# Feature maps of the key-sum loop: another form, another order, and the first chunk combined tile by tile

### What does this kernel compute?

```
h = _layernorm(x, axis=-1) * (1 + cb) + sb
x = x + gb * _L0_ffn_ref(h, ...)              # top 2 of 8 experts, weights cw
h = _layernorm(x, axis=-1) * (1 + ca) + sa
q = _split_heads(h @ wq.T, 16); k = ...; v = ...
qf = elu(q) + 1.0                             # = max(q, 0) + exp(min(q, 0))
kf = elu(k) + 1.0
k_sum = sum(kf, axis=-2)
kv = einsum('bhsd,bhse->bhde', kf, v)
```

### Which lines change?

ScalarE now reads the bank twice in sequence for a feature: it writes max(-x, 0), then in place exp of minus that. VectorE makes the feature in one instruction from the bank, max(x, 0) plus ScalarE's result. GpSimd makes no additions any more. Queries are projected, and their features made, ahead of keys and values. The gathers of chunk 1 are issued in two halves with chunk 0's reciprocal deviation between them; from then on a chunk's gathers come ahead of the reciprocal deviation of the chunk before it. Chunk 0 is combined tile by tile, each tile on its own semaphore.

```diff
+                def gather(c, tiles=range(TILES)):
                     if c >= YR:
                         g.wait_ge(x2_ready, c - YR + 1)
-                    for t in range(TILES):
+                    for t in tiles:
                         for r in range(2):
                             g.indirect_dma_start(yg[:, c % YR, t, r, :], None, d["xs"],
-                                                 bass.IndirectOffsetOnAxis(s["pos"][:, c, t, r:r + 1], 0)).then_inc(gathered[c % YR], 16)
+                                                 bass.IndirectOffsetOnAxis(s["pos"][:, c, t, r:r + 1], 0)).then_inc(gathered[c % YR] if c else first_gathered[t], 16)
+
+                def rstd_of(c):
+                    g.wait_ge(stats_ready, c + 1)
+                    nc.gpsimd.tensor_scalar(rstd[:], mv[:, :, 1], 1e-5, None, ALU.add).then_inc(rsum_ready, 1)
+                    g.wait_ge(rsum_ready, c + 1)
+                    nc.gpsimd.tensor_tensor(rstd[:], rstd[:], halfneg[:], ALU.pow).then_inc(rstd_ready, 1)
 
 ...
-                gather(1)
-                for step in range(-1, STEPS):
-                    c = step + 1
-                    if live(c):
-                        g.wait_ge(stats_ready, c + 1)
-                        nc.gpsimd.tensor_scalar(rstd[:], mv[:, :, 1], 1e-5, None, ALU.add).then_inc(rsum_ready, 1)
-                        g.wait_ge(rsum_ready, c + 1)
-                        nc.gpsimd.tensor_tensor(rstd[:], rstd[:], halfneg[:], ALU.pow).then_inc(rstd_ready, 1)
-                    if live(step + 3):
-                        gather(step + 3)
-                    a = step
-                    if live(a):
-                        if a:
-                            g.wait_ge(sum_done, a)
-                        for t in range(TILES):
-                            g.wait_ge(kexp_ready, 4 * a + t + 1)
-                            g.wait_ge(kpos_ready, 4 * a + t + 1)
-                            nc.gpsimd.tensor_tensor(kf[:, t, :], kneg[:, t, :], kpos[:, t, :], ALU.add).then_inc(kf_ready, 1)
-                        for h in range(KH):
-                            g.wait_ge(qexp_ready, 2 * a + h + 1)
-                            g.wait_ge(qpos_ready, 2 * a + h + 1)
-                            nc.gpsimd.tensor_tensor(s["qfT"][:, a, h, :], qneg[:, h, :], qpos[:, h, :], ALU.add).then_inc(qf_ready, 1)
+                gather(1, (0, 1))
+                rstd_of(0)
+                gather(1, (2, 3))
+                for step in range(STEPS):
+                    if live(step + 2):
+                        gather(step + 2)
+                    if live(step + 1):
+                        rstd_of(step + 1)
 
 ...
-                            pe.wait_ge(qneg_ready, 2 * a)
-                            pe.wait_ge(qpos_ready, 2 * a)
+                            pe.wait_ge(qf_ready, 2 * a)
                         for h in range(KH):
                             for t in range(TILES):
 ...
                     if live(a):
                         pe.wait_ge(hT_act, a + 1)
                         pe.wait_ge(hT_dve, a + 1)
-                        for t in range(TILES):
-                            if a:
-                                pe.wait_ge(kneg_ready, 4 * (a - 1) + t + 1)
-                                pe.wait_ge(kpos_ready, 4 * (a - 1) + t + 1)
-                                pe.wait_ge(v_ready, 4 * (a - 1) + t + 1)
-                            for k in range(KH):
-                                last = nc.tensor.matmul(bank[2 + t][:], hT[:, k, t * P:(t + 1) * P], wkv[:, k, :], start=k == 0, stop=k == KH - 1)
-                            last.then_inc(kv_proj, 1)
                         for h in range(KH):
                             for k in range(KH):
                                 last = nc.tensor.matmul(bank[h][:], wq[:, k, h * P:(h + 1) * P], hT[:, k, :], start=k == 0, stop=k == KH - 1)
                             last.then_inc(q_proj, 1)
 ...
+                        for t in range(TILES):
+                            if a:
+                                pe.wait_ge(kf_ready, 4 * (a - 1) + t + 1)
+                            for k in range(KH):
+                                last = nc.tensor.matmul(bank[2 + t][:], hT[:, k, t * P:(t + 1) * P], wkv[:, k, :], start=k == 0, stop=k == KH - 1)
+                            last.then_inc(kv_proj, 1)
 
 ...
             @block.scalar
             def _(act):
+                act.wait_ge(const_set, 3)
                 for c in range(NC):
                     act.wait_ge(trans_done, c * 2 + 1)
                     if c:
-                        act.wait_ge(q_proj, 2 * c)
+                        act.wait_ge(kv_proj, 4 * c)
                     nc.scalar.activation(hT[:, 0, :], bank[0][:], ACT.Identity, bias=s["modc"][:, 8:9], scale=s["modc"][:, 10:11]).then_inc(hT_act, 1)
+                    for h in range(KH):
+                        act.wait_ge(q_proj, 2 * c + h + 1)
+                        if c:
+                            act.wait_ge(qf_ready, 2 * (c - 1) + h + 1)
+                        nc.scalar.activation(qneg[:, h, :], bank[h][:], ACT.Relu, scale=-1.0).then_inc(qneg_ready, 1)
+                        act.wait_ge(qneg_ready, 2 * c + h + 1)
+                        nc.scalar.activation(qneg[:, h, :], qneg[:, h, :], ACT.Exp, scale=-1.0).then_inc(qexp_ready, 1)
                     for t in range(TILES):
-                        act.wait_ge(kneg_ready, 4 * c + t + 1)
+                        act.wait_ge(kv_proj, 4 * c + t + 1)
                         if c:
                             act.wait_ge(kf_ready, 4 * (c - 1) + t + 1)
                             act.wait_ge(sum_done, c)
-                        nc.scalar.activation(kpos[:, t, :], bank[2 + t][:, 0:D], ACT.Relu).then_inc(kpos_ready, 1)
+                        nc.scalar.activation(kneg[:, t, :], bank[2 + t][:, 0:D], ACT.Relu, scale=-1.0).then_inc(kneg_ready, 1)
                         nc.scalar.activation(vt[:, t, :, 0:P], bank[2 + t][:, D:2 * D].rearrange("p (h n) -> p h n", h=KH), ACT.Copy).then_inc(v_ready, 1)
-                        nc.scalar.activation(kneg[:, t, :], kneg[:, t, :], ACT.Exp).then_inc(kexp_ready, 1)
-                    for h in range(KH):
-                        act.wait_ge(qneg_ready, 2 * c + h + 1)
-                        if c:
-                            act.wait_ge(qf_ready, 2 * (c - 1) + h + 1)
-                        nc.scalar.activation(qpos[:, h, :], bank[h][:], ACT.Relu).then_inc(qpos_ready, 1)
-                        nc.scalar.activation(qneg[:, h, :], qneg[:, h, :], ACT.Exp).then_inc(qexp_ready, 1)
+                        act.wait_ge(kneg_ready, 4 * c + t + 1)
+                        nc.scalar.activation(kneg[:, t, :], kneg[:, t, :], ACT.Exp, scale=-1.0).then_inc(kexp_ready, 1)
 ...
 
             @block.vector
             def _(v):
                 def combine(c):
-                    v.wait_ge(gathered[c % YR], 16 * 2 * TILES * (c // YR + 1))
-                    for r in range(2):
+                    if c == 0:
                         for t in range(TILES):
-                            last = nc.vector.scalar_tensor_tensor(X[:, c, t, :], yg[:, c % YR, t, r, :], s["cw"][:, c, t, r:r + 1], X[:, c, t, :],
+                            v.wait_ge(first_gathered[t], 32)
+                            nc.vector.scalar_tensor_tensor(X[:, 0, t, :], yg[:, 0, t, 0, :], s["cw"][:, 0, t, 0:1], X[:, 0, t, :],
+                                                           ALU.mult, ALU.add).then_inc(half_added, 1)
+                            v.wait_ge(half_added, t + 1)
+                            last = nc.vector.scalar_tensor_tensor(X[:, 0, t, :], yg[:, 0, t, 1, :], s["cw"][:, 0, t, 1:2], X[:, 0, t, :],
                                                                   ALU.mult, ALU.add)
-                        last.then_inc(half_added if r == 0 else x2_ready, 1)
-                        v.wait_ge(half_added if r == 0 else x2_ready, c + 1)
+                        last.then_inc(x2_ready, 1)
+                    else:
+                        v.wait_ge(gathered[c % YR], 16 * 2 * TILES * ((c + YR - 1) // YR if c % YR == 0 else c // YR + 1))
+                        for r in range(2):
+                            for t in range(TILES):
+                                last = nc.vector.scalar_tensor_tensor(X[:, c, t, :], yg[:, c % YR, t, r, :], s["cw"][:, c, t, r:r + 1], X[:, c, t, :],
+                                                                      ALU.mult, ALU.add)
+                            last.then_inc(half_added if r == 0 else x2_ready, 1)
+                            if r == 0:
+                                v.wait_ge(half_added, TILES + c)
+                    v.wait_ge(x2_ready, c + 1)
 ...
-                        v.wait_ge(q_proj, 2 * c)
+                        v.wait_ge(kv_proj, 4 * c)
                     nc.vector.tensor_scalar(hT[:, 1, :], bank[1][:], s["modc"][:, 11:12], s["modc"][:, 9:10], ALU.mult, ALU.add).then_inc(hT_dve, 1)
```

(33 more changed lines are left out.)

### Where does the old version spend its time?

The page is one execution under the profiler, slowest core; times in us unless marked ns, Lnnn a source line. Parts: engine busy times, 40 slices in busy tenths (PEclk is TensorE's granted clock), DMA queues, the critical chain, the costliest instruction groups (busy, mean ns, idle before and its releaser), DMA issues. The chain is left out here.

```text
span 2865.6 us, 36495 instructions
## 1 busy us (share of the span) xinstructions
PE 2505.9 (87%) x13932; PEld 1518.0 (53%) x13932; DVE 918.4 (32%) x2004; ACT 1494.0 (52%) x2164; POOL 470.9 (16%) x497
## 2 busy tenths in 40 slices
PE   5868589995776776599999999999996899999999
PEld 3656478883445554122222222222222788888888
DVE  3545512223545666121031102102111433333332
ACT  1222022221333444699999999999995322323222
POOL 0124500005732443110010010001000100000000
PEclk7989789997888888799999999999998999999999
DMA  5932266662101222611031122001002100000000
GB/s 186 430 118 76 81 233 231 238 216 86 56 16 37 76 87 81 147 53 34 28 109 55 40 71 66 16 11 42 17 9 90 76 23 23 23 23 23 23 8 8
DMA packets 109753, 233.79 MB, mean 82 GB/s; under 512 B 17260, under 2 KB 55404, under 8 KB 106748
## 3 DMA queue, kind: packets, MB, share of 16 engines
q1 hardware_dynamic: 103436, 214.68, 22.3%
q0 software_dynamic: 6144, 16.79, 1.8%
HBM read 133.89 MB, written 97.58 MB: 81 GB/s over the span
## 5 line engine op out<-in xcount | busy, mean ns | idle before, releaser
L1642 ACT ACTIVATE sm_prob<-sm_s 128x1024 f32<-128x1024 f32 (+3 forms) x1152 | 985.3, 1133 | 48.2 <-PE sm_s L1604 42.6
L1620 PE MATMUL sm_o<-sm_prob,s_vx 128*17 128x512 f32 (+3 forms) x4608 | 570.3, 567 | 19.1 <-DVE sm_o_sb L1655 8.7
L1604 PE MATMUL sm_s<-sm_qst,sm_kst 50*128 50x512 f32 (+3 forms) x2304 | 492.6, 467 | 37.1 <-DMA sm_qst<-shT 25.3
L1604 PEld LDWEIGHTS sm_s<-sm_qst,sm_kst 50*128 50x128 f32 x2304 | 208.5, 185 | 591.2 <-ACT sm_prob L1642 523.3
L1584 POOL TENSOR_SCALAR_AFFINE_SELECT sm_prob<-sm_prob 128x512 f32<-128x512 f32 x128 | 83.3, 651 | 907.0 <-ACT sm_prob L1642 907.0
L1655 DVE COPY sm_o_sb<-sm_o 128x512 f32<-128x512 f32 x32 | 22.0, 689 | 578.1 <-PE sm_o L1620 577.9
L1659 DVE RECIPROCAL sm_o_n<-sm_den 128x512 f32<-128x512 f32 x32 | 107.3, 3353 | 293.6 <-DMA sm_den<-den 293.6
L1620 PEld LDWEIGHTS sm_o<-sm_prob,s_vx 128*17 128x17 f32 x4608 | 76.5, 95 | 166.3 <-issue 126.4
L1900 ACT ACTIVATE f_ha<-f_up 128x512 f32<-128x512 f32 x96 | 57.4, 598 | 170.2 <-PE f_up L1826 170.2
L744 ACT ACTIVATE ex_hid<-ex_u,ex_w 128x256 f32<-128x256 f32 x78 | 32.7, 470 | 217.3 <-PE ex_u L705 217.3
L705 PE MATMUL ex_u<-ex_xT,ex_w 128*128 128x256 f32 x624 | 143.1, 383 | 0.0
(11 more groups left out here) (305 smaller groups left out, 3744.5 us busy)
## 6 DMA issues: line engine op xcount, KB each, us to landing
xs<-l_zeros SPq DMA_DIRECT2D x16, 2176.0 KB, 49.2
ex_w<-w2s SPq DMA_DIRECT2D x39, 640.0 KB, 5.8
ex_w<-in_w SPq DMA_DIRECT2D x39, 514.0 KB, 3.8
ex_xt<-xs SPq DMA_DIRECT2D x39, 256.0 KB, 2.7
xs<-ex_y SPq DMA_DIRECT2D x39, 256.0 KB, 2.4
kT<-pq_turned SPq DMA_DIRECT2D x8, 1024.0 KB, 4.3
qT<-pq_turned SPq DMA_DIRECT2D x8, 1024.0 KB, 4.1
sm_kst<-kT SPq DMA_DIRECT2D x64, 128.0 KB, 3.0
```

The costliest lines, as they stand in the source:

```text
L1604: last = nc.tensor.matmul(ps_s[m % PAIRS][:, a, q0:], kst[64 * a:64 * a + 50, g % 2, pair, kc * CH + j * P:kc * CH + (j + 1) * P], qst[64 ...
L1620: last = nc.tensor.matmul(ps_o[u % 2][32 * h:32 * h + VW, q0:], vx[:, kc, j, (g * GH + h) * VW:(g * GH + h + 1) * VW], prob[:, n % RING, h ...
L1642: nc.scalar.activation(prob[:, n % RING, 2 * pair:2 * pair + 2, q0:], ps_s[(2 * n + pair) % PAIRS][:, :, q0:], ACT.Exp).then_inc(exp_done, 1)
```

### What were the times without the change?

| what | value |
| --- | --- |
| median of 3 runs | 2867.45 us (2863.06 to 2867.61) |
| the profiled execution's own time, and its span | 2867.36 us, 2865.6 us |
| first gather of the stage issued | 666.52 us |
| last gather of chunk 0 issued, gathers landed and combination of chunk 0 begins | 675.34 us, 678.17 us |
| projection of keys and values begins, chunk 0 and chunk 7 | 693.95 us, 825.87 us: 18.85 us a chunk |
| one gather on GpSimd, and the gap behind it | 0.95 us, 0.30 us |
| first instructions of the next stage | 846.14 us |
| busy from 743 to 783 us (40 us): TensorE, VectorE, ScalarE, GpSimd | 30.85, 23.07, 14.36, 29.69 us |
| granted TensorE clock, 703 to 743, 743 to 783, 783 to 823 us | 0.83, 0.87, 0.91 |

### Faster or slower?

The kernel now needs 1.6% less time.

| | before | after |
| --- | --- | --- |
| median of 4 runs | 2865.26 us (2862.94 to 2867.61) | 2820.53 us (2816.54 to 2821.25) |
| profiled execution: its own time, its span | 2867.36 us, 2865.6 us | 2820.29 us, 2818.3 us |
| first gather of the stage issued | 666.52 us | 665.29 us |
| first projection of chunk 0 | 693.95 us | 687.61 us |
| first projection of chunk 7 | 825.87 us | 781.88 us |

The ratio is 0.9841 (95% interval 0.9824 to 0.9858): 44.7 us less by the medians. In the two profiled executions the stage is 48.66 us shorter; it also began 1.23 us earlier, and what follows it took 2.59 us longer (2818.3 - 796.25 = 2022.05 against 2865.6 - 846.14 = 2019.46). 48.66 + 1.23 - 2.59 is the 47.3 us between the spans. The 1.23 us lie ahead of the changed stage; whether the 2.59 us behind it have to do with the change is taken up where the barrier is.

A forecast was written before the change was run, and what follows sets the result against it. TensorE's chunk was taken to bound the loop: 16 us once and 13.4 us six times, 96.4 against 131.9 us, 35.5 less; with 5 us at the start, 40 together, less 2 for hand-overs: 2829 us, range 2820 to 2842.

The forecast's parts named there:

- the end of the stage: Tail, 825.87 to 838.15 us, claimed to stay about 12.3 us; a barrier follows, so nothing later can take gains back.
- The cause that was forecast: Chunk loop: a chain through TensorE and GpSimd sets the pace at 18.85 us a chunk; the change takes GpSimd's additions away.
- both waits: TensorE behind the last projection: 1.81 us until transposes may reuse the query banks, then 5.83 us without keys.
- the mean of 18.85 us a chunk: Loop before the change: the table's time per chunk, taken seven times as 131.9 us.
- The chunk, forecast at 13.4 us: TensorE's chunk after the change: 10.5 us of projections and 3.0 us behind them, above both other engines, six times.
- the bubble behind 10.5 us of projections: TensorE after the projections: last key tile's features, then hT, with hand-overs 3.0 us, hiding transposes and most of the sum.
- VectorE's load: VectorE's work in a chunk after the change: about 0.8 + 5.2, 1.4 + 1.4 + 1.8, some 11.5 us.
- the warmer clock: TensorE's chunk: 13.4 us was claimed to hold with a warmer clock than the 0.87 granted before.
- The 2 us kept back for hand-overs: Whole stage: 2 us allowed for hand-overs against the 40 us of gains together.
- The start, forecast at 5 us: Chunk 0: an earlier deviation removes the 5.95 us wait but for 1.3 us, so it begins about 5 us earlier.
- a second chunk of 16 us: Second chunk of the loop: waits for gathers issued later and takes 16 us.
- The way to the other side: Loop: gathers' landing or the longer VectorE chain, combination stretched, pace it at 19.5 us a chunk, giving 2870 us.

### Why was the prediction right in direction and too small in size?

The prediction was 2829 us with a range of 2820 to 2842; the kernel took 2820.53 us, at the range's edge: 44.7 us less than before where 38 were forecast. The step that failed is the end of the stage, which the forecast put at no gain: the gap ahead of the next stage shrank by 6.34 us. The cause that was forecast did act, and it is larger.

**The main cause: TensorE no longer waits between chunks.** The forecast was that TensorE idles before the change, first until the two banks of the queries are free and then for features that GpSimd adds only behind its eight gathers, and that both waits go. They went. In the seven intervals between the first projections of the eight chunks TensorE was idle for 26.4 us before and 1.6 us after, and its busy time for the same work fell from 105.5 to 92.7 us, as the granted clock rose from 0.87 to 0.98: 131.92 us became 94.27. Before, the waits for the banks came at each of seven chunks, 1.50 to 3.61 us and 12.9 us together; the waits for the additions came at three, 2.42, 5.23 and 5.83 us. The forecast read the chunk with the longest of these as if it were every chunk; its terms, taken from the mean of 18.85 us a chunk, do not depend on that.

It takes both parts of the change. With the additions alone put back on GpSimd, queries still ahead, the kernel took 2858.09 us, 37.6 us more than the changed kernel, and the seven intervals 126.66 us. With the order of the projections alone undone it took 2846.0 us, 25.5 us more, and the intervals 121.52 us. So of the 37.65 us that the intervals lost, the new order without the other part gives about 5.3, taking the additions off GpSimd without the order 10.4, and the remaining 22 us come only when both are there. Of the 37.6 us, 6.6 are GpSimd's drain and not the loop.

The trace of the kernel before shows one more link that the forecast did not have: GpSimd's additions held up VectorE's combination of a later chunk, which took 8.85 us instead of 3.37, and GpSimd then sat idle for 4.73 us until that chunk's statistics were there, ahead of its next gathers and additions. No run takes this apart from the lateness of the additions.

**The chunk, forecast at 13.4 us, measured 12.96.** This is the first mis-sized term. I took the bubble behind 10.5 us of projections as 3.0 us, set by the chain through the features of the last key tile and then hT, the transposed rows scaled on their way out of PSUM (the two are 13.5, and the forecast wrote 13.4). The projections take 10.3 us between starts. That chain takes 2.3 us: the projections end at about 727.4 us and hT ends at 729.70. TensorE's own transposes and sum behind them, 0.88 + 1.78 us between starts, are longer, so nothing is left of the bubble, and 10.3 + 2.66 us are the chunk. 0.44 us in each of six chunks is 2.6 us. VectorE's load was also put too high, at 11.5 us, where its own terms add up to 10.6; it is busy for 10.03. The forecast that the warmer clock holds was right: it is 1.00 in these chunks and was 0.87 before. The 12.8 us by which TensorE's busy time fell in the seven intervals are, as the work is the same, nearly all the clock's share of the gain.

**The tail and the barrier: the step that failed.** The prediction left the end of the stage as it was and said of the barrier behind it only that it keeps gains in. The time from the last chunk's first projection to kvx, where VectorE takes the sums out of PSUM, did stay, 12.28 and 12.72 us. But the barrier itself had a price in view in the kernel before: GpSimd's last addition ended 1.4 us after kvx began, and its drain, the instruction that ends an engine's part of a stage, 5.35 us behind that. With GpSimd idle since 775 us it is hidden, and the gap from kvx to the next stage fell from 7.99 to 1.65 us. A single GpSimd instruction of 0.20 us placed behind the last sum brought the gap back to 6.39 us. These 6.3 us are most of what the forecast lacked of the stage, which became 48.66 us shorter where 40 were added up; the chunk intervals gave 2.15 us more than forecast. The 2 us kept back for hand-overs were not needed.

Not all of it reached the whole time: behind the stage the program took 2.59 us longer than before. The three kernels in which GpSimd's drain was over early (the changed one, and those with only the order or only the start undone) took 2021.4 to 2022.1 us for this rest, and the three in which it held the barrier (the kernel before, the additions put back, the 0.20 us instruction added) 2018.5 to 2019.5 us. That suggests that some 2 to 3 us of the 6.34 are given back later; with one trace of each, and the difference spread over several stages, it is not shown.

**The start, forecast at 5 us and a second chunk of 16 us.** Measured 5.1 and 16.5 us, but the 5 us came out by luck. The forecast had them from VectorE's wait for chunk 0's reciprocal deviation, 5.95 us, of which 1.3 were to be left. 2.99 us were left, so this gave 2.96 us; the other 2.15 us come from combining chunk 0 tile by tile while its gathers still land, for which the forecast had no term. With the old start put back, both together, the stage was 3.96 us longer, not 5.1, mainly because the changed kernel waits 1.57 us for chunk 1 that the old start hides.

**The way to the other side** was gathers or VectorE pacing the loop, with the combination stretched. It did not happen: in the full loop no combination waits for a gather, each takes 3.37 us, and VectorE is busy for 10.0 us of 12.97. GpSimd is closer than its 9.0 us of busy time say: with the gaps between its gathers its program takes 11.4 us, and it is idle for 1.52 us a chunk.

### What carries over to other kernels?

Where an engine issues DMAs in program order, arithmetic queued behind them is late by all of them, however short it is: look at what stands ahead of it before asking what it costs. In a loop where one engine's outputs free the buffers of its next step, put first the product whose buffers the next step takes over, so that the other product's work covers their readers; but this pays fully only once nothing else paces the loop: 5.3 us of chunk intervals here with GpSimd in the way, 27.3 us without. At the end of a stage read each engine's drain and not only its last instruction, and in a stage in which GpSimd issues gathers let it finish early.

### What did the runs show of the hardware?

- In this stage, in which GpSimd issues gathers, its drain ends 5.3 us behind its last arithmetic instruction: 839.55 to 844.9, 775.17 to 780.5 and 796.94 to 802.2 us in three kernels. In three stages without gathers it ended 0.06 to 0.07 us behind. VectorE's took 0.78 us after.
- TensorE's clock can fall after a short wait. With keys ahead of queries, after 2.17 us of idle time at each chunk, the sum of keys times values took 3.3 to 3.6 us and the granted clock of a chunk was 0.90, a mix of the two levels, 1.2 and 2.4 GHz. After 1.50 us of idle time the sum of the kernel before took 1.95 us, at a granted clock of 1.00, at 751.51 and at 824.08 us. The first of the two:

```profile
750.61 1.06 PE L905 MATMUL lk_ps<-s_ident,lk_xh 128*128 128x128 f32 x8 [1.50 <-ACT lk_qpos L950]
751.51 1.95 PE L912 MATMUL lk_ps<-lk_vt,lk_kf 128*128 128x129 f32 x16
```

- VectorE's combination and GpSimd's additions hold each other up. This is the combination of chunk 2 in the kernel before, from the timeline of VectorE, the record of all instructions of its line (columns as for the drains), and GpSimd's work in that time and the next thing behind it:

```profile
710.25 8.85 DVE L959 SCALAR_TENSOR_TENSOR s_xres<-lk_yg,s_cw,s_xres 128x256 f32<-128x256 f32 x8
L959 DVE SCALAR_TENSOR_TENSOR s_xres<-lk_yg,s_cw,s_xres x64: 471/478/5961, 678.2 to 811.4; 128x256 f32<-128x256 f32 x64
```

```profile
711.12 2.76 POOL L883 TENSOR_TENSOR lk_kf<-lk_kneg,lk_kpos 128x256 f32<-128x256 f32 x4
713.84 2.48 POOL L887 TENSOR_TENSOR s_qfT<-lk_qneg,lk_qpos 128x512 f32<-128x512 f32 x2
721.06 0.23 POOL L871 TENSOR_SCALAR lk_rstd<-lk_mv 128x4 f32<-128x4 f32 x1 [4.73 <-DVE lk_mv L970]
```

8.85 us are 3.37 and 5.48, and the additions took 5.2. The longest of these VectorE instructions took 5.96 us where the median is 0.48, so that one was held through all six additions and not let in between two. This is not the rule: with the additions on GpSimd alone put back a combination took 5.7 to 6.3 us and its longest instruction 1.49 us, and the six additions beside it took 5.6 us. After the change none is stretched, the longest takes 0.49 us, with gathers being issued beside it all the time. The Trainium skill, "SBUF — State Buffer", section "Who interferes with whom", states that a VectorE instruction with two SBUF inputs contends with a GpSimd instruction that reads SBUF, through a shared read interface. This trace agrees: both inputs of the combination and of the additions lie in SBUF, and 5.48 us of stretch stand beside 5.24 us of additions.
